# A new table of slots for five engine queues, with three products moved from GpSimd to VectorE

## Chip, cores and metric

The kernel runs on one core of one Trainium2 chip. The metric is the device time of one execution in microseconds (us), shown as the median of the runs listed; lower is better. The engines are called by the names of the profile: PE (TensorE), PEld (its weight loads), ACT (ScalarE), DVE (VectorE), POOL (GpSimd) and SP (SyncE, which only issues DMAs here).

## What is computed

Two layers, each a selective scan (Mamba) block and a feed-forward block, with residual sums, on x of 4 x 256 tokens x 256 channels; the scan's input comes from a context of 4 x 256 x 128.

```python
# scan block (z = layernorm(x), gates the output)
u = silu(conv4(in_proj(ctx)) + b);  dt_lo, Bm, Cm = split(x_proj(u))       # 8, 16, 16 rows
delta = softplus(dt_proj(dt_lo) + bias);  A = -exp(A_log)
state = state * exp(delta_t * A) + (delta_t * u_t) * B_t                   # over 256 steps, 16 states
y_t = sum_n state[n] * C_t[n];  x = x + (y + D * u) * silu(layernorm(x))
# feed-forward block, layer 0 (dense, 256 -> 1024 -> 256)
x = x + (silu(h @ wg.T) * (h @ wu.T)) @ wd.T          # h = layernorm(x)
# feed-forward block, layer 1 (8 experts of 176, the best 2 of each token)
w = softmax over the two largest of h @ gate_w, scattered to 8 columns
x = x + sum_e w[:, e] * ((silu(h @ w1[e]) * (h @ w3[e])) @ w2[e])
```

## The kernel before

**Work.** There are nine passes, each one layer of one batch element of 256 tokens. ORDER is layer 0 of elements 0 and 1 (passes 0, 1), layer 1 of both (2, 3), layer 0 of elements 2 and 3 (4, 5), layer 1 of element 2 (6), and layer 1 of element 3 in two halves of 128 tokens (7, 8). So passes 2, 3, 6, 7 and 8 have experts, and the others the dense feed-forward. A pass has eight scan blocks, two halves of the channels by four groups; there are 72, and block k belongs to pass k // 8.

**A scan block** goes through four engines. ACT writes the decay exp(delta A) into one of two PSUM tiles, hp[k % 2] (L847, four instructions). POOL multiplies the spread input by B into one of eight buffers of `ring` (L1184, `times_b`). DVE scans the two (L993). The product with C is made by DVE (L1000) or, where C_ON_POOL says so, by POOL (L1197): then the scan writes the ring buffer itself and frees hp at once. A hp tile takes the decay of block k+2 only after block k has left it. PE sums the states of four blocks into one half of a pass (L645, `sum_half`); `times_b` of block k waits for the sum that read the same buffer eight blocks earlier.

**After both sums of a pass:** DVE multiplies with the gate (L1017, `gate_y`; the gate itself is `gate_silu` on ACT, L872, with a table load ahead and one behind), PE turns the result (L655), DVE adds it to x (L1044) and takes statistics (L1022, L1027), POOL makes the normaliser (L1210 to L1218), ACT applies it (L881), PE turns it (L665), ACT keeps it (L891).

**Feed-forward.** In a dense pass PE multiplies with wg and wu in four groups (L691). In a pass with experts PE first makes the routing scores (L675), DVE picks the two best (L1087 to L1098) and makes the weights `wtok` (L1108 to L1116), and PE multiplies with w1 and w3 in groups of 352 columns (L696). ACT takes the tanh (L906), DVE makes silu from it (L1057). The product of silu and the other branch, `hidden`, is made by DVE straight from PSUM (L1067 dense, L1072 experts), or, where HIDDEN_ON_POOL says so, by POOL (L1204) from an SBUF copy `upc` that ACT makes first (L915 dense, L921 experts, the latter with the routing weight multiplied in, so it waits for wtok). PE turns the hidden tiles of experts (L707; ACT keeps them, L931) and multiplies with the last weight (L716 dense, L727 experts); DVE adds to x (L1082). The dense product L716 walks the hidden tiles in pairs and waits before each pair.

**Order.** Each of the five queues is a program of its own, in a fixed order; nothing is chosen at run time. SLOT gives each step of each kind a number, its slot; the queues walk the slots upward and issue what is theirs, steps of one slot in the order of the kinds in SLOT:

```python
def schedule():
    at = {}
    for kind, slots in SLOT.items():
        for index, slot in zip(indices(kind), slots, strict=True):
            if used(kind, *index):
                at.setdefault(slot, []).append((kind, *index))
    return at
```

DVE's scan of block k stands at slot 8k, its product with C at 8k + 4, fixed by TICK = 4; ACT's decays go with them. All other steps stand where SLOT puts them. An instruction waits on semaphores for what it reads and for the buffer that it writes, and everything behind it on its engine waits with it. The PSUM banks for products (`gen0` to `gen2`, and the hp tiles before and after the scans) are given out by `bank_uses`, which reads the slots too.

## Time and profile before

| | us |
|---|---|
| three runs | 366.01, 367.1, 370.63 |
| median | 367.1 |
| the profiled execution | 371.45 |
| its span in the trace | 368.6 |
| PE busy | 322.0 (87%) |
| DVE busy | 287.1 (78%) |
| POOL busy | 273.8 (74%) |
| ACT busy | 262.2 (71%) |
| mean granted clock of PE | 0.949 of full |

The profiled execution's own time is 2.85 us more than its span. A timeline row is one run of like instructions on one engine: its start, its length, the engine, the line, the operation, what it writes and reads, how many; in brackets, how long the engine stood idle before it, and which instruction's end let it go on.

### The profile page before, as it was taken

What the parts mean: (1) busy time and instruction counts of PE and PEld (TensorE: products, weight loads), DVE (VectorE), ACT (ScalarE), POOL (GpSimd) and SP (SyncE); (2) the same over time, 40 slices, a digit from 0 to 9 for tenths busy, and PEclk for the clock granted to TensorE, in tenths of its full rate; (3) what the DMA queues carried; (4) which work ended last, traced back from release to release, by engine and by line L of the source; (5) the groups of instructions that cost most, each with busy time, mean ns of one, the idle gap of its engine ahead of it and who ended that gap; (6) DMA issues with size and microseconds to landing.
All of it is one profiled execution on the core that took longest, in us unless ns stands there. A gap on an engine that the chain in (4) does not pass through costs nothing.

```text
span 368.6 us, 5571 instructions
## 1 busy us (share of the span) xinstructions
PE 322.0 (87%) x1700; PEld 217.1 (59%) x1700; DVE 287.1 (78%) x402; ACT 262.2 (71%) x561; POOL 273.8 (74%) x212
## 2 busy tenths in 40 slices
PE   3877498649988989599889999999999999999996
PEld 2642143237666647345664667778877756776765
DVE  1170998899989979869998789989999779966130
ACT  2499998877756989868765889854687786743271
POOL 0117999999999999789974999999999467331211
PEclk9989599858999999889989999999999999999999
DMA  7369756963874530018332530078230114000000
GB/s 227 115 159 227 307 110 152 318 259 98 193 145 108 121 106 17 1 33 196 87 86 57 122 102 15 2 167 153 54 76 11 29 30 115 2 15 17 0 14 14
DMA packets 33437, 37.42 MB, mean 102 GB/s; under 512 B 3288, under 2 KB 31896, under 8 KB 32640
## 3 DMA queue, kind: packets, MB, share of 16 engines
q1 hardware_dynamic: 33120, 36.81, 38.7%
q10 hardware_dynamic: 288, 0.26, 0.3%
q8 instruction: 13, 0.21, 0.3%
q14 instruction: 16, 0.13, 0.1%
HBM read 18.97 MB, written 1.31 MB: 55 GB/s over the span
## 4 chain that ended last, share of the span: by engine, by line
PE 23%; POOL 19%; issue 8%; DVE 4%; ACT 4%; POOLq 0%; ACTq 0%; DVEq 0%
POOL ring L1184 9%; PE gen L696 8%; PE gen L727 4%; POOL ring L1197 4%; PE hp L696 3%; POOL hid L1204 3%; PE yps L645 2%; PE gen L716 2%; DVE ring L993 1%; ACT upc L921 1%; ACT hp L847 1%; POOL rstd L1213 1%; POOL val L508 1%; POOL val L503 1%; POOL val L518 1%
## 5 line engine op out<-in xcount | busy, mean ns | idle before, releaser
L1184 POOL TENSOR_TENSOR ring<-spread,bcrep 128x1024 f32<-128x1024 f32 (+2 forms) x72 | 151.4, 2118 | 4.5 <-DMA spread<-val 3.7
L847 ACT ACTIVATE hp<-spread,par 128x256 f32<-128x256 f32 (+2 forms) x288 | 115.5, 443 | 25.0 <-DVE ring L1000 16.3
L993 DVE TENSOR_TENSOR_SCAN hp<-hp,ring 128x1024 f32<-128x1024 f32 (+2 forms) x53 | 104.3, 1968 | 3.5 <-POOL ring L1184 2.0
L696 PE MATMUL gen<-w,xnt 128*128 128x352 f32 x216 | 74.1, 484 | 6.5 <-ACT upc L921 4.1
L1204 POOL TENSOR_TENSOR hid<-th,upc 128x352 f32<-128x352 f32 (+1 forms) x25 | 26.2, 1052 | 47.5 <-ACT upc L921 27.8
L696 PEld LDWEIGHTS gen<-w,xnt 128*128 128x128 f32 x216 | 39.7, 195 | 32.1 <-ACT upc L921 6.2
L1000 DVE TENSOR_TENSOR ring<-hp,bcrep 128x1024 f32<-128x1024 f32 (+1 forms) x53 | 56.0, 1057 | 0.8
L993 DVE TENSOR_TENSOR_SCAN ring<-hp,ring 128x1024 f32<-128x1024 f32 x19 | 43.3, 2282 | 3.9 <-ACT hp L847 3.9
L1197 POOL TENSOR_TENSOR ring<-ring,bcrep 128x1024 f32<-128x1024 f32 x19 | 44.7, 2356 | 0.0
L613 PE MATMUL gen<-ctxt,hid 128*128 128x512 f32 (+1 forms) x64 | 31.7, 658 | 12.9 <-DVE hid L1123 7.7
L727 PE MATMUL gen<-w,hid 128*128 128x256 f32 x176 | 39.9, 381 | 0.1
L645 PE MATMUL yps<-ring,par 128*32 128x256 f32 (+1 forms) x576 | 34.4, 382 | 2.4 <-POOL ring L1197 1.7
L727 PEld LDWEIGHTS gen<-w,hid 128*128 128x128 f32 x176 | 32.7, 190 | 6.3 <-ACT hid L931 1.0
L691 PE MATMUL gen<-xnt,wg 128*128 128x256 f32 x128 | 31.8, 400 | 1.8 <-ACT xnt L891 1.8
L691 PE MATMUL gen<-xnt,wu 128*128 128x256 f32 x128 | 31.1, 392 | 1.1 <-DVE th L1057 1.1
L613 PEld LDWEIGHTS gen<-ctxt,hid 128*128 128x128 f32 x64 | 15.1, 243 | 28.2 <-issue 27.1
L716 PE MATMUL gen<-wd,hid 128*128 128x256 f32 x128 | 28.9, 381 | 1.6 <-POOL hid L1204 0.8
L645 PEld LDWEIGHTS yps<-ring,par 128*32 128x32 f32 x576 | 18.5, 116 | 18.8 <-issue 13.5
L1057 DVE SCALAR_TENSOR_TENSOR th<-th,gen 128x352 f32<-128x352 f32 (+1 forms) x41 | 23.5, 577 | 7.2 <-ACT th L906 6.8
L691 PEld LDWEIGHTS gen<-xnt,wg 128*128 128x128 f32 x128 | 24.8, 199 | 7.1 <-ACT xnt L891 2.7
L691 PEld LDWEIGHTS gen<-xnt,wu 128*128 128x128 f32 x128 | 24.6, 196 | 7.3 <-issue 2.4
L906 ACT ACTIVATE th<-gen 128x352 f32<-128x352 f32 (+1 forms) x41 | 20.6, 507 | 11.3 <-PE gen L696 7.9
(118 smaller groups left out, 399.3 us busy)
## 6 DMA issues: line engine op xcount, KB each, us to landing
spread<-val SPq DMA_DIRECT2D x112, 128.0 KB, 2.3
bcrep<-bc_rows SPq DMA_DIRECT2D x32, 256.0 KB, 6.5
w<-w_t SPq DMA_DIRECT2D x3, 1408.0 KB, 8.7
spread<-val SPq DMA_DIRECT2D x32, 64.0 KB, 2.0
xs<-x SPq DMA_DIRECT2D x2, 512.0 KB, 7.5
wg<-w_gate_t SPq DMA_DIRECT2D x1, 1024.0 KB, 5.1
wu<-w_up_t SPq DMA_DIRECT2D x1, 1024.0 KB, 6.9
wd<-w_down_t SPq DMA_DIRECT2D x1, 1024.0 KB, 9.0
```

Of the source, the lines that this page charges most:

```text
L613: last = nc.tensor.matmul(ps[:, 0:L * nb], wconv[:, lay * HV + h, k, :], ctxt[:, b0:b0 + nb, k:k + L], start=(k == 0), stop=(k == DC - 1))
L645: last = nc.tensor.matmul(yps[GC * g:GC * (g + 1), h, 0:k], sely, states(ring[:, (NG * n + g) % NR], p, k)[:, m, :], start=False, stop=(m ...
L691: last = nc.tensor.matmul(ps[:, a * L:(a + 1) * L], w[:, k, (2 * j + a) * P:(2 * j + a + 1) * P], tokens(p)[:, k, :], start=(k == 0), stop ...
L696: last = nc.tensor.matmul(ps[:, 0:EC], tokens(p)[:, k, i * P:(i + 1) * P], w[:, k, EC * c:EC * (c + 1)], start=(k == 0), stop=(k == KX - 1))
L716: last = nc.tensor.matmul(ps[:, t * DX:(t + 1) * DX], hid[:, p % 2, k, t * P:(t + 1) * P], wd[:, k, :], start=(k == 0), stop=(k == HID // ...
L727: last = nc.tensor.matmul(ps[:, 0:DX], hidt[t][:, k, :], w2[:, k, :], start=(k == 0), stop=(k == NK - 1))
L847: ins = nc.scalar.activation(states(hp[k % 2][:], p, n)[:, m, :], spread[:, g, 0, h, 0:n], ACT.Exp, scale=aneg[:, a:a + 1])
L993: nc.vector.tensor_tensor_scan(by_b if c_on_pool(k) else tile, tile, by_b, 0.0, ALU.mult, ALU.add)\
L1000: nc.vector.tensor_tensor(states(ring[:, k % NR], p, step_of(p)), states(hp[k % 2][:], p, n)[:, :, n - step_of(p):n], rows_bc(p, 1), ALU.m ...
L1184: ins = nc.gpsimd.tensor_tensor(to, spread[:, g, 1, h, 0:n].unsqueeze(1).to_broadcast([P, NM, n]), rows_bc(p, 0), ALU.mult)
L1197: nc.gpsimd.tensor_tensor(tile, tile, rows_bc(p, 1), ALU.mult)\
L1204: nc.gpsimd.tensor_tensor(hidden_cols(p, j), buffer(th, first_group(p) + j, p), buffer(upc, pool_groups(p, j) - 1, p), ALU.mult).then_inc( ...
```

## The change

No code changes, only three tables of numbers. SLOT gets new numbers throughout (two of its first lines stand below); HIDDEN_ON_POOL and C_ON_POOL lose entries.

```diff
 HIDDEN_ON_POOL = ((0, 0, 1, 1),
                   (0, 1, 1, 0),
-                  (1, 1, 1, 1, 1, 0, 0, 1),
+                  (1, 1, 0, 1, 1, 0, 0, 1),
                   (1, 0, 1, 0, 0, 0, 0, 1),
                   (1, 0, 1, 1),
-                  (0, 0, 1, 1),
+                  (0, 0, 0, 1),
...
-             (1, 0, 1, 0, 1, 0, 0, 0),
+             (0, 0, 1, 0, 1, 0, 0, 0),
              (1, 0, 0, 0, 1, 1, 1, 0),
-             (0, 0, 1, 0, 0, 0, 0, 1),
-             (1, 0, 0, 1, 0, 1, 0, 0))
+             (1, 0, 1, 0, 0, 1, 0, 1),
+             (1, 0, 0, 1, 0, 0, 0, 0))
...
-    "make_a": (-134,),
-    "constants": (-49,),
+    "make_a": (-115,),
+    "constants": (-78,),
```

In words: the third hidden group of pass 2 (experts, 352 columns) and the third of pass 5 (dense, 512 columns) go from POOL to DVE, and with them their two `upc` copies on ACT fall away (one L921 pair, one L915). The product with C of block 40 (the first of pass 5) goes from POOL to DVE. The entries of C_ON_POOL for passes 7 and 8 change nothing, since `c_on_pool` leaves these passes out. The order of SP's DMAs is the same. ACT has two table loads fewer in the whole program, both near its end.

On POOL, the stretch that begins with the product with C of block 21 (pass 2); `ring` is `times_b`, `hid` the hidden product of pass 1 (its groups 1 and 2), and L1210 to L1218 a normaliser. Before:

```order
L1197 TENSOR_TENSOR ring<-ring,bcrep 128x1024
L1184 TENSOR_TENSOR ring<-spread,bcrep 128x1024
L1204 TENSOR_TENSOR hid<-th,upc 128x512 x2
L1184 TENSOR_TENSOR ring<-spread,bcrep 128x1024 x4
L1210 TENSOR_TENSOR ve<-mv,eps 128x2
L1213 TENSOR_TENSOR rstd<-ve,half 128x2
L1215 TENSOR_TENSOR nmean<-mv,minus 128x2
L1218 TENSOR_TENSOR shift<-nmean,rstd 128x2
```

After, the like stretch:

```order
L1197 TENSOR_TENSOR ring<-ring,bcrep 128x1024
L1204 TENSOR_TENSOR hid<-th,upc 128x512
L1184 TENSOR_TENSOR ring<-spread,bcrep 128x1024 x4
L1204 TENSOR_TENSOR hid<-th,upc 128x512
L1210 TENSOR_TENSOR ve<-mv,eps 128x2
L1213 TENSOR_TENSOR rstd<-ve,half 128x2
L1215 TENSOR_TENSOR nmean<-mv,minus 128x2
L1218 TENSOR_TENSOR shift<-nmean,rstd 128x2
```

The second hidden product of pass 1, which stood right behind the first, now stands behind four rings.

On DVE, from the weights of the first routing (pass 2, `wtok`) on; hp is scanned in place, L1017 is `gate_y` of pass 3's first half. Before:

```order
L1116 TENSOR_TENSOR wtok<-m 128x16
L993 SCALAR_TENSOR_TENSOR hp<-hp,ring 128x1024
L1000 TENSOR_TENSOR ring<-hp,bcrep 128x1024
L1057 SCALAR_TENSOR_TENSOR th<-th,gen 128x352
L1017 TENSOR_TENSOR sz<-yps,sz 128x256
L993 SCALAR_TENSOR_TENSOR hp<-hp,ring 128x1024
```

After:

```order
L1116 TENSOR_TENSOR wtok<-m 128x16
L1027 BN_AGGR mv<-bns 128x2 x2
L1057 SCALAR_TENSOR_TENSOR th<-th,gen 128x352
L993 SCALAR_TENSOR_TENSOR hp<-hp,ring 128x1024
L1000 TENSOR_TENSOR ring<-hp,bcrep 128x1024
L993 SCALAR_TENSOR_TENSOR hp<-hp,ring 128x1024
L1057 SCALAR_TENSOR_TENSOR th<-th,gen 128x352
L1000 TENSOR_TENSOR ring<-hp,bcrep 128x1024
L1072 SCALAR_TENSOR_TENSOR hid<-th,wtok,gen 128x176 x2
L1017 TENSOR_TENSOR sz<-yps,sz 128x256
L993 SCALAR_TENSOR_TENSOR hp<-hp,ring 128x1024
```

Before, one scan stands between `wtok` and `gate_y`; now two do, and `gate_y` has one scan, one product with C and one hidden product (L1072, the one taken from POOL) more ahead of it.

On ACT, the same place: L847 is the decays, L921 the copies `upc` that wait for `wtok`, L872 `gate_silu` with a table load on each side. Before:

```order
L906 ACTIVATE th<-gen 128x352
L847 ACTIVATE hp<-spread,par 128x256 x2
L921 ACTIVATE upc<-gen,wtok 128x176 x2
L847 ACTIVATE hp<-spread,par 128x256 x2
L872 ACT_TABLE_LOAD
L872 ACTIVATE sz<-xs,shift,rstd 128x256 x2
L874 ACT_TABLE_LOAD
L921 ACTIVATE upc<-gen,wtok 128x176 x2
L906 ACTIVATE th<-gen 128x352
L847 ACTIVATE hp<-spread,par 128x256 x4
```

After:

```order
L921 ACTIVATE upc<-gen,wtok 128x176 x2
L847 ACTIVATE hp<-spread,par 128x256 x4
L861 ACTIVATE yps<-u,par 128x256 x2
L921 ACTIVATE upc<-gen,wtok 128x176 x2
L847 ACTIVATE hp<-spread,par 128x256 x4
L906 ACTIVATE th<-gen 128x352
L872 ACT_TABLE_LOAD
L872 ACTIVATE sz<-xs,shift,rstd 128x256 x2
L874 ACT_TABLE_LOAD
L847 ACTIVATE hp<-spread,par 128x256 x2
```

The second `upc` now stands ahead of `gate_silu` and of its two table loads, and more decays go ahead of them too.

## Rows read from the trace of the kernel before

**Rows 1.** Stretches: their length, busy time of each engine, PE clock, DMA share, GB/s.

```profile
37.00:100.00 63.00, 48.72 (x239) 27.37 (x241) 59.52 (x46) 53.38 (x108) 61.79 (x35) 0.81 0.69 204
100.00:144.00 44.00, 39.50 (x228) 28.48 (x218) 40.66 (x43) 33.40 (x67) 43.53 (x32) 1.00 0.49 110
144.00:160.00 16.00, 11.44 (x54) 6.21 (x56) 12.86 (x28) 13.65 (x24) 13.32 (x11) 0.79 0.01 2
160.00:180.00 20.00, 17.58 (x101) 9.92 (x91) 18.46 (x19) 15.20 (x39) 18.35 (x13) 1.00 0.48 111
180.00:200.00 20.00, 18.61 (x101) 12.57 (x102) 17.78 (x33) 11.05 (x28) 12.93 (x11) 0.91 0.43 100
200.00:240.00 40.00, 39.11 (x210) 26.29 (x209) 35.10 (x42) 34.49 (x72) 39.78 (x24) 1.00 0.23 56
240.00:280.00 40.00, 39.40 (x238) 32.00 (x240) 36.61 (x37) 26.07 (x59) 39.69 (x27) 1.00 0.49 106
280.00:330.00 50.00, 49.06 (x317) 35.91 (x310) 44.21 (x85) 35.98 (x104) 28.89 (x40) 1.00 0.13 35
330.00:368.00 38.00, 34.12 (x172) 23.94 (x171) 11.10 (x42) 14.89 (x29) 4.77 (x8) 1.00 0.03 11
```

**Rows 2.** Timeline of PE: start, length, line, operation, [idle before, who ended it].

```profile
136.51 7.17 PE L716 MATMUL gen<-wd,hid 128*128 128x256 f32 x32 [0.78 <-DVE xs L1044]
...
150.34 1.45 PE L696 MATMUL gen<-w,xnt 128*128 128x352 f32 x4 [0.31 <-DVE th L1057]
155.00 2.72 PE L696 MATMUL gen<-w,xnt 128*128 128x352 f32 x4 [3.21 <-ACT upc L921]
157.65 3.15 PE L645 MATMUL yps<-ring,par 128*32 128x256 f32 x32
...
177.77 1.93 PE L645 MATMUL yps<-ring,par 128*32 128x256 f32 x32 [0.30 <-POOL ring L1197]
```

**Rows 3.** Timeline of ACT around the first routing.

```profile
154.25 0.71 ACT L921 ACTIVATE upc<-gen,wtok 128x176 f32<-128x176 f32 x2 [1.45 <-DVE wtok L1116]
...
155.73 1.28 ACT L872 ACT_TABLE_LOAD   x1
...
162.27 0.71 ACT L921 ACTIVATE upc<-gen,wtok 128x176 f32<-128x176 f32 x2 [2.85 <-issue]
```

**Rows 4.** Timeline of DVE: the first routing, and one of each moved operation.

```profile
154.05 2.29 DVE L993 TENSOR_TENSOR_SCAN hp<-hp,ring 128x1024 f32<-128x1024 f32 x1
...
160.88 0.42 DVE L1017 TENSOR_TENSOR sz<-yps,sz 128x256 f32<-128x256 f32 x1 [2.86 <-PE yps L645]
161.22 2.29 DVE L993 TENSOR_TENSOR_SCAN hp<-hp,ring 128x1024 f32<-128x1024 f32 x1
...
163.84 1.21 DVE L1000 TENSOR_TENSOR ring<-hp,bcrep 128x1024 f32<-128x1024 f32 x1
...
172.20 0.70 DVE L1072 SCALAR_TENSOR_TENSOR hid<-th,wtok,gen 128x176 f32<-128x176 f32 x2 [0.34 <-PE gen L696]
...
245.94 0.68 DVE L1067 SCALAR_TENSOR_TENSOR hid<-th,gen 128x512 f32<-128x512 f32 x1
```

**Rows 5.** Timeline of POOL: rings of the start, pass 1's hidden tiles, both routings.

```profile
30.07 13.89 POOL L1184 TENSOR_TENSOR ring<-spread,bcrep 128x1024 f32<-128x1024 f32 x6 [2.17 <-DMA spread<-val]
...
128.80 2.50 POOL L1204 TENSOR_TENSOR hid<-th,upc 128x512 f32<-128x512 f32 x2
131.25 9.34 POOL L1184 TENSOR_TENSOR ring<-spread,bcrep 128x1024 f32<-128x1024 f32 x4
...
155.12 0.93 POOL L1204 TENSOR_TENSOR hid<-th,upc 128x352 f32<-128x352 f32 x1 [2.52 <-ACT upc L921]
...
165.66 0.93 POOL L1204 TENSOR_TENSOR hid<-th,upc 128x352 f32<-128x352 f32 x1 [1.59 <-ACT upc L921]
...
175.27 2.36 POOL L1197 TENSOR_TENSOR ring<-ring,bcrep 128x1024 f32<-128x1024 f32 x1
...
198.45 0.93 POOL L1204 TENSOR_TENSOR hid<-th,upc 128x352 f32<-128x352 f32 x1 [6.47 <-ACT upc L921]
```

More of the change, by code:

```diff
@@ L160 @@
-    "seed_y": (-59, 102, 154, 222, 278, 342, 420, 459, 551),
-    "sum_half": (51, 72, 86, 129, 174, 210, 235, 266, 281, 306, 337, 380, 412, 435, 487, 504, 592, 638),
-    "gate_y": (51, 75, 124, 128, 185, 197, 230, 265, 317, 332, 366, 381, 443, 451, 498, 518, 591, 699),
-    "gate_stats": (-112, -28, 157, 217, 420, 478),
-    "gate_aggr": (-111, -28, 170, 217, 425, 479),
-    "gate_power": (-120, -95, 163, 210, 444, 483),
-    "gate_silu": (-97, -45, 183, 228, 438, 486),
-    "turn_y": (72, 131, 212, 268, 315, 385, 453, 553, 662),
@@ new lines @@
+    "constants": (-78,),
+    "conv": (-108, -85, -74, -68, -37, -30, 0, 25, 54, 57),
+    "conv_silu": (-105, -103, -92, -67, -47, -37, 31, 51, 55, 65),
+    "conv_u": (-65, -24, 43, 54, 61, 64),
+    "project_x": (-84, -15, -7, 146, 285),
+    "keep_x": (-102, -45, 40, 158, 308),
+    "project_dt": (-84, -12, 68, 192, 286),
+    "dt_abs": (-102, 6, 68, 198, 312),
+    "dt_exp": (-102, 13, 68, 203, 312),
+    "dt_more": (18, 18, 69, 203, 318),
+    "dt_ln": (-102, 20, 92, 213, 334),
+    "lost": (-110, -43, 75, 217, 330),
@@ new lines @@
+    "gate_y": (62, 65, 123, 130, 181, 194, 239, 263, 300, 327, 380, 387, 450, 452, 512, 520, 613, 745),
+    "gate_stats": (-121, -77, 155, 216, 437, 475),
+    "gate_aggr": (-112, -77, 166, 223, 437, 476),
+    "gate_power": (-124, -123, 147, 227, 434, 476),
+    "gate_silu": (-94, -48, 180, 239, 440, 486),
+    "turn_y": (69, 115, 199, 259, 306, 397, 465, 572, 752),
+    "add_y": (69, 132, 194, 271, 335, 393, 456, 530, 746),
+    "ffn_stats": (70, 140, 197, 271, 336, 396, 457, 547, 747),
+    "ffn_aggr": (71, 143, 199, 271, 337, 403, 465, 551, 773),
@@ new lines @@
+    "ffn_power": (47, 133, 205, 261, 338, 411, 466, 763, 807),
+    "ffn_norm": (76, 148, 204, 280, 350, 405, 469, 625, 706),
+    "turn_x": (69, 145, 206, 264, 337, 423, 474, 602, 793),
+    "keep_xt": (83, 156, 215, 284, 352, 421, 476, 652, 736),
+    "route": (210, 268, 475, 639, 800),
+    "top2": (216, 284, 476, 608, 791),
+    "route_exp": (218, 288, 484, 666, 743),
+    "route_w": (221, 290, 483, 676, 797),
+    "gate": (79, 88, 100, 107, 153, 157, 174, 184, 208, 212, 220, 231, 232, 244, 253, 261, 268, 269, 279, 282, 291,
+             301, 302, 324, 360, 369, 385, 407, 427, 427, 440, 447, 482, 482, 489, 498, 510, 512, 528, 570, 635, 640,
+             659, 669, 806, 810, 810, 810),
@@ new lines @@
+    "hidden": (110, 115, 116, 129, 174, 174, 193, 193, 229, 237, 238, 244, 247, 251, 261, 288, 290, 293, 306, 308,
+               327, 332, 334, 355, 383, 384, 388, 405, 438, 445, 450, 462, 479, 487, 489, 493, 509, 515, 520, 622,
+               688, 700, 769, 778, 799, 808, 810, 810),
+    "turn_h": (252, 255, 256, 256, 262, 264, 295, 297, 313, 344, 346, 377, 507, 507, 523, 539, 575, 593, 710, 734,
+               746, 810, 810, 810),
+    "keep_h": (259, 259, 264, 268, 272, 285, 327, 328, 337, 355, 360, 378, 496, 496, 518, 521, 547, 566, 684, 698,
+               715, 812, 812, 812),
@@ L203 @@
+    "down": (128, 140, 204, 205, 262, 289, 329, 418, 420, 424, 466, 469, 581, 599, 774, 813),
+    "add_down": (153, 215, 283, 322, 349, 404, 424, 474, 605, 654, 786, 816),
 }
```

70 lines of the change are left out of this document (19 added, 51 removed), and 12 rows, old and new, of the table SLOT.

## Prediction

> **What bounds the kernel now.** I read the page's busy shares first, then busy time by stretches, then the waits, then the timelines where the waits are long. No engine is full over the whole span, so a share of the span decides nothing; the stretches do [rows 1]. From 37 to 144 POOL is busy 61.79 of 63 us and 43.53 of 44: the scans go as fast as POOL makes rings, and what matters there is how much work stands on POOL before a step, not where a short step stands on another engine. From 200 on PE is busy 39.11 of 40, 39.40 of 40 and 49.06 of 50 us, and 34.12 of the last 38, which are a queue of products behind the last scan. There, whatever lead PE has goes to the end, and little more can be gained: the idle time of PE from 200 to 330 is 0.89 + 0.60 + 0.94 = 2.43 us. In between, from 144 to 200, no engine is full: PE is busy 11.44 of 16 and POOL 13.32 of 16, then 17.58 and 18.35 of 20, then 18.61 and 12.93 of 20. Time is lost in this middle part, and this is where the change can act.
>
> What is lost there can be read as a knot. ACT copies `upc` as soon as `wtok` is there at 154.25 [rows 3]; PE had waited 3.21 us for it, and then ran at the lower clock: four records of L696 took 2.72 us where four took 1.45 before, and the sum of the first half of pass 3 took 3.15 where the next one takes 1.93 [rows 2]. The mean granted clock of 144 to 160 is 0.79 of full [rows 1], a mixture of the two levels, 1.2 and 2.4 GHz. DVE has `gate_y` in its order ahead of the next scan; it waited 2.86 us for that late sum, so that two scans start 7.17 us apart (154.05 and 161.22) [rows 4]. ACT went into the table load of `gate_silu` at 155.73 and made its next `upc` only at 162.27 [rows 3]; POOL waited for `upc` 2.52 and 1.59 us [rows 5]. The second knot is the next routing: POOL stood 6.47 us before 198.45 [rows 5].
>
> **The change, part by part.**
>
> *Work.* POOL loses a product with C, 2.36, and hidden products of 352 and 512 columns, 0.93 and 2.50 / 2 = 1.25 [rows 5]: 4.54 us. DVE takes 1.21 + 0.70 + 0.68 = 2.59 us [rows 4]. ACT loses the copies, 0.71 [rows 3] and one like it. Only the 0.93 falls before 200 and in the knot. The rest falls where PE is the full one, so I count it as nothing there: PE's own queue covers it, down to the 2.43 us that PE stands idle. DVE's 2.59 is covered as well, since DVE has 40 - 35.10 and 40 - 36.61, that is 8.29 us free from 200 to 280 [rows 1]. Without that cover it would cost its 2.59.
>
> *Start and first layer.* Steps of ACT and PE change places here: two decays fall behind a normaliser with its two table loads (1.28 each, the length of the row at 155.73 [rows 3]). That can put four early scans back by at most the decays' delay, for which I take 1.5 us as an estimate, one table load and a little. POOL has as much work as before up to block 16 and is full, so it takes this back: 0, with 1.5 as the far end.
>
> *Pass 1's hidden product behind four rings.* Up to this instruction POOL now has three rings more: it ended at 128.80 + 2.50 = 131.3, and will end at about 131.3 + 3 x 9.34 / 4 = 138.3 [rows 5]. Before PE's third pair of L716 stand four of the sixteen steps of the first tile, 8 of 32 records, a quarter of 7.17, so that it starts at 136.51 + 1.8 = 138.3 [rows 2]. On these numbers the cover is exactly used up. PE reaches L716 a little earlier than before, since a project_x fills its wait for the layer norm, so PE will stand up to 2.5 us and end L716 0.3 to 1.3 us late. I take 0.3. What stands behind it is the routing of pass 2.
>
> *The first knot.* Now `upc` is ahead of `gate_silu` and its loads on ACT, and DVE has two scans ahead of `gate_y`. POOL has one hidden product fewer ahead of the product with C of block 31, and that product stands ahead of a ring where it stood behind one: 0.93 + 2.34 = 3.27 us less. It ran at 175.27 and its end let PE make the sum of the second half of pass 3 at 177.77 [rows 2, 5]. So 3.27 is what the order gives by itself. If POOL's two waits vanish too, it is 3.27 + 2.52 + 1.59 = 7.38. Both waits were for `upc`: the first hung on `wtok`, which does not come earlier, the second follows on the `upc` that was late behind the table loads, which is moved ahead of them. I take half of the 4.11: 3.27 + 2.05 = 5.3.
>
> *The second knot.* The same steps as before run from that sum to the hidden product at 198.45, with the same lengths. It comes earlier by the lead of the first knot; no more is counted.
>
> *Tail.* Two table loads fewer of 1.28 lie under PE's queue: 0.
>
> **Sum:** 5.3 - 0.3 = 5.0 us. The profiled execution took 371.45, so its like would take 366.4. It is 4.35 above the median of the runs, 367.1, and I take the same step off that: 362.1, rounded to 362.
>
> *A rule against it.* While POOL made six rings at 30.07 with DVE all but idle, one took 13.89 / 6 = 2.32 us; with DVE at work four took 9.34, or 2.34 each [rows 5], and in 200 to 240 POOL and DVE were busy 39.78 and 35.10 of the same 40 us [rows 1]. So work moved between them costs what it lasts, and no more. The Trainium skill, in Perfetto Trace Analysis, Optimizing Scalar/DVE Operations, says that the two share a read port, so that offloading between them might not help. The trace does not bear it out for these operations. By that rule, DVE's 2.59 us would come off the gain and the time would be 364.7, inside rival two below.
>
> **The rivals.** *One: the knots open wholly.* Both waits of POOL go (7.38 - 0.3 = 7.1), and the relief of POOL behind 200 gives half of PE's 2.43: 8.3 us, 358.8. For it: PE loses 1.27 + 1.22 us to the lower clock in the first knot alone [rows 2], which a shorter wait would give back. Against it: `wtok` comes when the routing comes, and the routing is not earlier. The Trainium skill (TensorE: Matmul & The Clock Gate, Part 1, What's actually happening) says that the slow clock is the default and activity releases it; the trace agrees, 1.00 in the stretch ahead and 0.79 where PE stood 3.21 us. By that rule the clock's 2.49 us would come back with the wait.
>
> *Two: the lead is eaten.* DVE becomes the one that is late behind 160, where it is busy 18.46 of 20 [rows 1], and its 2.59 counts; the 1.5 of the start stays. Then 5.0 - 2.59 - 1.5 = 0.9 us are left: 366.2. For it: 92% busy. Against it: 8.29 us free behind 200.
>
> *Three, on the other side: pass 1's hidden product comes late and brings the clock down before the routing.* PE stands 2.5 us in L716 and ends it 1.3 late, then runs the lower clock for the first expert products (1.27 and 1.22, the prices of [rows 2]); 3.8 us, and the orders of the first knot win nothing, because their `upc` is late by as much: 371. It decides at the start of the four rings: every us that they begin behind 129 is a us of PE's wait. Against it: before, PE fell to the lower clock behind a wait of 3.21, longer than this one.
>
> **How the numbers follow.** The forecast, with its own range from 371.45 - 7.4 and 371.45 - 3.3 + 1.5 on the median's scale, 359.7 to 365.3: 0.39. Rival one, 357 to 359.7: 0.24. Rival two, 365.3 to 368: 0.24. Rival three, 369 and above: 0.13. The range 356.5 to 369 leaves out most of rival three and a little below rival one. About 2%, 7.3 us, is what a measurement of this kernel can tell from no change: the limits are 359.8 and 374.4. Below lies rival one and a rim of the forecast, 0.28; above, a part of rival three with more mishaps, 0.08; between them 0.64.
>
> **What would show it.** The sum of the second half of pass 3 (second half: the eighth L645) begins near 172.8 instead of 177.77, with a POOL wait under 2 us before it; PE's busy time from 195 to 330 stays gapless; the second routing's hidden product on POOL comes near 193 instead of 198.45. Right for rival one: a granted clock near 1.00 between 144 and 160. Right for rival two: PE waits for DVE behind 200. Right for rival three: L716 of pass 1 with a wait for POOL's L1204 inside it, and a granted clock under 0.79 behind it. The forecast is wrong if the eighth sum is not earlier, or if it is and the last product does not follow.

## The result, and the profile after

The changed kernel is slightly slower. Its median is 370.55 us over 20 runs (366.97 to 371.72), that of the kernel before 368.79 over the 20 runs taken with them (365.46 to 371.17); the ratio is 1.0052, with a 95% interval of 1.0027 to 1.0076. The forecast of 362.0 us is missed by 8.6, and the range of 356.5 to 369.0 too. Of the 8.6, 1.7 lie in the base, 367.1, the median of three runs; the rest is a gain of 5.1 that did not come and a loss of 1.8. The prediction had named 2% as what a measurement can tell from no change; with these many runs a loss of about 1.8 us can be told.

Four of the 20 runs of the changed kernel lie at 366.97 to 367.98 us, below a gap (the others take 369.4 and more), and the first profiled one, 367.88, is one of them, so that the rows below are from a second profile of a usual execution, 371.21 us (*after*), beside a second profile of the kernel before, 368.79 us, which is its median (*before again*).

Stretches of after: length, busy time of each engine, PE clock, DMA share, GB/s, as in [rows 1].

```profile
144.00:160.00 16.00, 12.73 (x67) 7.65 (x69) 14.97 (x30) 11.89 (x28) 14.07 (x11) 0.89 0.01 2
...
200.00:240.00 40.00, 38.32 (x190) 26.07 (x192) 37.04 (x41) 33.56 (x69) 39.09 (x24) 1.00 0.27 64
...
280.00:330.00 50.00, 47.37 (x295) 34.66 (x288) 41.99 (x82) 34.73 (x101) 25.32 (x37) 1.00 0.13 32
```

Beside [rows 1]: the first knot (144 to 160) did improve, PE from 11.44 to 12.73 us and its clock from 0.79 to 0.89. What was to stay as it was behind 200 did not: PE is busy 38.32 of 40 us where it was 39.11, and 47.37 of 50 where it was 49.06.

Where the time went is read best at points where PE has done the same products in both kernels: the ends of certain last products. These are their rows on the timeline of PE (start, length, line, operation; in brackets the idle time before and who ended it), with the eighth sum of the routing's stretch and one row of L696. Before again:

```profile
136.23 7.17 PE L716 MATMUL gen<-wd,hid 128*128 128x256 f32 x32 [0.78 <-DVE xs L1044]
...
177.76 1.93 PE L645 MATMUL yps<-ring,par 128*32 128x256 f32 x32 [0.32 <-POOL ring L1197]
...
182.35 4.91 PE L727 MATMUL gen<-w,hid 128*128 128x256 f32 x22
...
205.97 5.01 PE L727 MATMUL gen<-w,hid 128*128 128x256 f32 x22
...
287.67 1.46 PE L716 MATMUL gen<-wd,hid 128*128 128x256 f32 x6
...
316.35 4.91 PE L727 MATMUL gen<-w,hid 128*128 128x256 f32 x22
...
359.33 4.91 PE L727 MATMUL gen<-w,hid 128*128 128x256 f32 x22
```

After:

```profile
136.32 1.99 PE L716 MATMUL gen<-wd,hid 128*128 128x256 f32 x8 [0.78 <-DVE xs L1044]
139.17 5.45 PE L716 MATMUL gen<-wd,hid 128*128 128x256 f32 x24 [0.85 <-POOL hid L1204]
...
154.45 4.19 PE L696 MATMUL gen<-w,xnt 128*128 128x352 f32 x8 [1.58 <-ACT upc L921]
...
174.31 1.93 PE L645 MATMUL yps<-ring,par 128*32 128x256 f32 x32
176.18 0.98 PE L707 MATMUL gen<-par,hid 128*128 128x128 f32 x7
177.00 1.35 PE L696 MATMUL gen<-w,xnt 128*128 128x352 f32 x4
...
181.05 4.99 PE L727 MATMUL gen<-w,hid 128*128 128x256 f32 x22
...
206.15 5.02 PE L727 MATMUL gen<-w,hid 128*128 128x256 f32 x22
...
287.75 1.89 PE L716 MATMUL gen<-wd,hid 128*128 128x256 f32 x8
...
318.35 5.02 PE L727 MATMUL gen<-w,hid 128*128 128x256 f32 x22
...
361.65 4.91 PE L727 MATMUL hp<-w,hid 128*128 128x256 f32 x22
```

Start plus length gives the ends, and the differences between ends give the pieces:

| piece, up to the end of | before again | after | difference |
|---|---|---|---|
| A: pass 1's last product (2nd L716) | 143.40 | 144.62 | +1.22 |
| B: first routing, to the last product of pass 2's first 128 tokens (1st L727) | 43.86 | 41.42 | -2.44 |
| C: second routing (pass 3's), to that of pass 2's other 128 tokens (2nd L727) | 23.72 | 25.13 | +1.41 |
| D: rest of pass 3, passes 4 and 5, to the 4th L716 | 78.15 | 78.47 | +0.32 |
| E: third routing, to that of pass 6's first 128 tokens (5th L727) | 32.13 | 33.73 | +1.60 |
| F: to the last L727 | 42.98 | 43.19 | +0.21 |
| together | 364.24 | 366.56 | +2.32 |

The medians differ by 1.76, the two spans by 2.3. So the knot that the change aimed at was loosened, and other places took more than that: in this pair of profiles the way to 144 us, the second routing and the third.

How far a piece of one profile can be trusted is seen from the profiles of all the kernels below. E can be: it is 33.72 or 33.73 us in all six with the new numbers there, and 32.13 or 32.14 in the ten whose numbers are the old ones from 340 on. C cannot. With the old numbers from pass 1's end to there it is 23.7 us in three profiles and 25.4 in three others, and the kernel before is among both, because the same eight L696, behind the same two waits of PE (0.38 and 0.77 us), run at 2.4 GHz in one profile and at 1.2 for a part in the other. Timelines of PE, the first profile of the kernel before, then before again:

```profile
189.99 4.17 PE L696 MATMUL gen<-w,xnt 128*128 128x352 f32 x8
```

```profile
189.99 2.61 PE L696 MATMUL gen<-w,xnt 128*128 128x352 f32 x8
```

With the new numbers C is 25.06 to 25.14 in six profiles, none with the lower clock in it, and 26.71 in a seventh, where the clock fell at L727. So the new second routing costs 1.4 us against one profile of the kernel before and nothing against the other (25.35). A holds chance too: the first scan begins anywhere from 35.1 to 37.8 us, and at 35.07 and 37.60 in the two profiles of the changed kernel.

### The profile page after: what moved, and what is told of

It is laid out like the page before. It is cut to its first block and busy times, and to the rows that moved or that the text cites. A ratio compares the mean times of both kernels' runs of the same rounds, so it can differ in the third digit from the quotient of the medians.

```text
span 366.1 us, 5565 instructions
## 1 busy us (share of the span) xinstructions
PE 315.2 (86%) x1700; PEld 213.6 (58%) x1700; DVE 291.6 (80%) x406; ACT 258.3 (71%) x556; POOL 269.4 (74%) x209
## 5 line engine op out<-in xcount | busy, mean ns | idle before, releaser
L847 ACT ACTIVATE hp<-spread,par 128x256 f32<-128x256 f32 (+2 forms) x288 | 115.6, 443 | 18.5 <-DVE ring L1000 10.6
L993 DVE TENSOR_TENSOR_SCAN hp<-hp,ring 128x1024 f32<-128x1024 f32 (+2 forms) x54 | 106.6, 1974 | 2.4 <-ACT hp L847 2.3
L696 PE MATMUL gen<-w,xnt 128*128 128x352 f32 x208 | 70.1, 479 | 8.2 <-DVE th L1057 3.4
L1204 POOL TENSOR_TENSOR hid<-th,upc 128x352 f32<-128x352 f32 (+1 forms) x23 | 24.1, 1051 | 49.2 <-ACT upc L921 41.8
L696 PEld LDWEIGHTS gen<-w,xnt 128*128 128x128 f32 x208 | 38.1, 194 | 32.8 <-DVE th L1057 5.7
L1197 POOL TENSOR_TENSOR ring<-ring,bcrep 128x1024 f32<-128x1024 f32 x18 | 42.3, 2361 | 1.0 <-DVE ring L993 1.0
L993 DVE TENSOR_TENSOR_SCAN ring<-hp,ring 128x1024 f32<-128x1024 f32 x18 | 40.8, 2277 | 0.8 <-ACT hp L847 0.8
L613 PE MATMUL gen<-ctxt,hid 128*128 128x512 f32 (+1 forms) x64 | 28.2, 599 | 12.8 <-DVE hid L1123 7.4
L645 PE MATMUL yps<-ring,par 128*32 128x256 f32 (+1 forms) x576 | 31.4, 358 | 4.7 <-POOL ring L1197 2.6
L716 PE MATMUL gen<-wd,hid 128*128 128x256 f32 x128 | 29.1, 382 | 2.5 <-POOL hid L1204 1.7
L727 PE MATMUL gen<-w,hid 128*128 128x256 f32 x132 | 29.8, 382 | 0.1
L716 PEld LDWEIGHTS gen<-wd,hid 128*128 128x128 f32 x128 | 23.8, 190 | 6.5 <-POOL hid L1204 2.5
```

What stands on the lines that cost most here:

```text
L613: last = nc.tensor.matmul(ps[:, 0:L * nb], wconv[:, lay * HV + h, k, :], ctxt[:, b0:b0 + nb, k:k + L], start=(k == 0), stop=(k == DC - 1))
L645: last = nc.tensor.matmul(yps[GC * g:GC * (g + 1), h, 0:k], sely, states(ring[:, (NG * n + g) % NR], p, k)[:, m, :], start=False, stop=(m ...
L696: last = nc.tensor.matmul(ps[:, 0:EC], tokens(p)[:, k, i * P:(i + 1) * P], w[:, k, EC * c:EC * (c + 1)], start=(k == 0), stop=(k == KX - 1))
L716: last = nc.tensor.matmul(ps[:, t * DX:(t + 1) * DX], hid[:, p % 2, k, t * P:(t + 1) * P], wd[:, k, :], start=(k == 0), stop=(k == HID // ...
L727: last = nc.tensor.matmul(ps[:, 0:DX], hidt[t][:, k, :], w2[:, k, :], start=(k == 0), stop=(k == NK - 1))
L847: ins = nc.scalar.activation(states(hp[k % 2][:], p, n)[:, m, :], spread[:, g, 0, h, 0:n], ACT.Exp, scale=aneg[:, a:a + 1])
```

## Which part of the change costs what

**Repeats.** Both kernels once more, unchanged.

> The kernel before, unchanged, timed and profiled again. Theory A (an execution's time goes by how long the PE clock was at its lower level in it, and the two profiled executions are of different kinds): the ratio is 1.000 within 0.003, the executions spread over 365 to 371 us as before, a lower mean clock goes with a longer time, and this profile differs from the first one (span 368.6, clock 0.949) by us where the granted clock differs, with the same order of waits. Theory B (the two profiles can be compared as they are, the change made the execution shorter by 2.5 us and its median is longer by chance): span again 368 to 369 with clock 0.949.

> The changed kernel, unchanged, timed and profiled again. Theory A: ratio 1.002 to 1.008, three quarters of the executions near 370.5 at a mean clock of 0.954 to 0.958 and one quarter near 367.5 at 0.967 to 0.972; a profile of the common kind shows the low clock longer between 37 and 100 or 144 and 160, and then every sum from there on later by 2 to 4 us. Theory B: a ratio of 0.99 to 1.00, span near 366.

Measured: 368.73 (ratio 1.0007, 0.9975 to 1.0039) and 370.75 (1.0055, 1.0030 to 1.0081). The loss is real, and two runs of one kernel differ by nothing that would hide it.

**The start alone, and the rest alone.** The tables were cut at slot 96, where DVE scans block 12, the fifth of pass 1: early_slots takes the new number of a step only where its old and its new one lie below 96, late_slots only where not. Of 722 changed numbers early_slots has 111, late_slots the other 611 and the three moved products. One line of the table against the kernel before, for early_slots and then for late_slots:

```diff
-    "log": (-96, -22, 90, 212, 338),
+    "log": (-103, -14, 84, 212, 338),
```

```diff
-    "log": (-96, -22, 90, 212, 338),
+    "log": (-96, -22, 90, 224, 331),
```

> The kernel before with the new slots only where both the old and the new slot of a step lie under 96 (the start and the passes 0 and 1's scans). Theory C (the loss is in the start: two decays behind two table loads, the waits at the start of the scans): ratio 1.005 to 1.010. Theory D (the loss is behind 200, where the lead of the knots is given back): ratio 0.997 to 1.002. If the new start is better by itself, as the first four sums of the profile after are earlier by 1.5 to 4.2 us: ratio 0.99.

> The changed kernel with the old slots where both slots of a step lie under 96, so that only what comes later is changed, with the three moved products. Theory C (loss in the start): ratio 0.985 to 0.995, the knots' gain of 3 to 7 us alone. Theory D (loss behind 200): ratio 1.003 to 1.010, with the eighth sum early by 4 us or more and the last ones late.

Measured: early_slots 371.68 (1.0098, 1.0059 to 1.0138), late_slots 368.66 (1.0019, 0.9994 to 1.0044). Putting the old start back wins 1.3 us by the ratios (1.0055 less 1.0019) and 2.1 by the medians; the two intervals overlap. In early_slots a ring of the second pass is late for its data as well (POOL waits 1.80 us for it, 0.41 before again), a seam of the cut, so its 1% is not all the start's. In the profiles the new start costs something only in some executions: counted from the first scan, pass 1's last product ends 105.9 to 107.1 us later in nine profiles with the old start, and 106.2, 107.0, 107.3, 108.5 and 109.0 us later in five with the new one.

**Is it the two decays behind the table loads?** early_decays is early_slots with the step whose two table loads stand ahead of them at its old number. It is the logarithm of the softplus (`dt_ln`, L809); the prediction calls it a normaliser:

```diff
-    "dt_ln": (-102, 20, 92, 216, 335),
+    "dt_ln": (-102, 30, 92, 216, 335),
```

> The run with early slots alone, with the table load of the start's softplus (L809 on ACT) put back behind the decays of block 5, where the kernel before has it. Theory S (the loss of the early slots comes from the decays of block 4 standing behind two table loads; scan 4 starts 13.0 us behind scan 0 instead of 12.3): scan 4 back at 12.3, ratio 1.004 to 1.007 instead of 1.0098. If POOL takes the decays' delay back, as the prediction said, and the loss comes later: ratio 1.008 to 1.011.

Measured: 373.28 (1.0138, 1.0090 to 1.0186). The fifth scan came earlier (11.6 us behind the first, where it is 13.0 in after), and the kernel did not become faster. The reason that the prediction gave for a costly start is not borne out, as far as this cut can tell (the seam is in it, and L809 itself comes later). None stands in its place: why the new start costs, where it does, is open.

**The first knot alone.** first_knot has the old start and the new numbers from 96 to 264 only, with the one product of pass 2 moved to VectorE; both_knots goes on to 330. The lines shown are the same in both.

```diff
-                  (1, 1, 1, 1, 1, 0, 0, 1),
+                  (1, 1, 0, 1, 1, 0, 0, 1),
...
-    "log": (-96, -22, 90, 212, 338),
+    "log": (-96, -22, 90, 224, 338),
```

> The kernel before with the new slots only between 96 and 264 (from pass 1's feed-forward to the first routing and what hangs on it) and with the one hidden product of pass 2 moved to DVE; start, second routing and tail are the old ones. Theory K (the first knot is won at equal work on PE, 2.2 us from the turn ahead of the routing to the end of the first expert down product, and the rest of the order gives it back): ratio 0.990 to 0.996, the end of that product 40 to 41.5 us behind the end of pass 1's dense down product instead of 43.6, and this lead kept to the end. Theory N (the knot's lead is only PE work put off to later): ratio 0.999 to 1.003.

> As the run with the first knot alone, but with the new slots up to 330, so that the second routing (pass 3) has its new order too. Theory K: 1.4 us of the lead are given back between the end of the first and of the second expert down product, because DVE has no idle time left there and PE waits for its silu: ratio 0.995 to 1.000, DVE busy over 19 of 20 us between 160 and 180. Theory L (the second routing only shows the lower PE clock or not, as in the two profiles before the change, 25.4 and 23.7 us for the same piece): the same ratio as with the first knot alone.

Measured: first_knot 368.04 (0.9981, 0.9953 to 1.0008), both_knots 371.86 (1.0085, 1.0054 to 1.0116). In both_knots PE stands 2.47 us before an L707 at 217.32, at the seam, and runs the L696 behind it at the lower clock, so its time says nothing on the second knot; its piece C does, 25.12 us as in after, with the old start. first_knot is the cleanest look at what the change was for. Its piece B is 40.33, 3.5 shorter than before again, and its piece C is 25.62, 1.9 longer. Its timelines of PE, and of DVE and POOL:

```profile
153.22 2.63 PE L696 MATMUL gen<-w,xnt 128*128 128x352 f32 x8 [1.58 <-ACT upc L921]
...
186.64 4.30 PE L696 MATMUL gen<-w,xnt 128*128 128x352 f32 x8
```

```profile
188.68 1.38 DVE L1098 CAST tif<-tix 128x4 f32<-128x4 uint32 x1
```

```profile
187.69 2.34 POOL L1197 TENSOR_TENSOR ring<-ring,bcrep 128x1024 f32<-128x1024 f32 x1
```

In the first knot the same L696 takes 2.63 us here and 4.19 in after, behind the same wait of 1.58: at 2.4 GHz here and at 1.2 for a part of it there. It is not the order that decides this: after_old_455 (below), which has the numbers of after up to there, takes 2.63 too, behind the same wait. In the second routing it is the other way: eight L696 take 4.30, behind waits of 0.59 and 0.77, where before again needs 2.61. Since the kernel before did the same in one of its two profiles, that is no price of first_knot's order either. Of the 3.5 us that B is shorter in this profile, the median of the runs shows 0.7, by the ratio, with an interval that includes no change.

**The moved products alone.** moved_only leaves every number as it was but one (the moved product of pass 2 must stand a little later), and moves all three products.

```diff
-             (1, 0, 1, 0, 1, 0, 0, 0),
+             (0, 0, 1, 0, 1, 0, 0, 0),
...
-    "hidden": (..., 225, 226, 228, ...),
+    "hidden": (..., 225, 238, 228, ...),
```

> The kernel before with its old slots, and only the three products moved from POOL to DVE (pass 2's third hidden product stands 12 slots later on DVE than it stood on POOL, since DVE makes it from PSUM). If POOL's relief of 4.5 us counts, ratio 0.988 to 0.995. If it counts only where it stands ahead of the routing (0.93 us), 0.997 to 1.000. If DVE's 2.6 us count, 1.003 to 1.007.

Measured: 375.93 (1.0204, 1.0161 to 1.0248). The moved hidden product of pass 5 is late on VectorE at its old place: in the timeline of PE the second part of L716 waits for it.

```profile
287.39 5.45 PE L716 MATMUL gen<-wd,hid 128*128 128x256 f32 x24 [2.52 <-DVE hid L1067]
```

So the move of products was no gain by itself; with the new order it costs little (piece D, +0.32). The profiled execution, 372.51, is the fastest of the six, so what else the median has lost is not seen.

**The third routing.** late_old_tail is late_slots with the old numbers from 467 on, after_old_455 is after with the old ones from 455 on. A piece of the table that is common to both:

```diff
-    "times_b": (..., 476, 495, 499, ...),
+    "times_b": (..., 485, 496, 511, ...),
```

> The run with late slots again, but with the old slots from 467 on (pass 6 and the two halves behind it). Theory T (pass 6 in its new order costs 1.6 us on PE, seen as 33.7 instead of 32.1 us from the end of pass 5's down product to the end of pass 6's first): ratio lower than that of the late slots by 0.003 to 0.005, about 0.998, and that piece back at 32 us. If the 1.6 us come from the earlier state of the buffers and not from the order: the ratio stays at 1.002.

> The changed kernel with the old slots from 455 on (12 slots earlier than the run with the old tail: the normaliser and the routing of pass 6 with what stands ahead of them are old too). Theory T2 (the 1.6 us of pass 6 come from its normaliser standing behind a ring on POOL, PE's wait for xnt 1.19 instead of 0.77 us, and from hidden products that come late): the piece from the end of pass 5's down product to the end of pass 6's first at 32.1 to 32.5 us instead of 33.7, ratio 1.001 to 1.003. If the cause stands further ahead: 33.2 us as with the old tail from 467 on, ratio 1.004.

Measured: late_old_tail 369.18 (1.0022, 0.9994 to 1.0050), after_old_455 369.43 (1.0020, 0.9989 to 1.0050). The first gives no gain over late_slots, the second wins 1.3 us by the ratios against after, with intervals that overlap. The two differ in the start and in the numbers from 455 to 467, and take the same time, so that in this pair the new start is not seen to cost. Timelines of PE in the third routing, after and then after_old_455:

```profile
291.28 1.06 PE L675 MATMUL gen<-par,xnt 128*128 128x8 f32 x8 [1.19 <-ACT xnt L891]
...
299.90 4.01 PE L696 MATMUL gen<-w,xnt 128*128 128x352 f32 x12 [0.33 <-ACT upc L921]
...
305.05 5.00 PE L696 MATMUL gen<-w,xnt 128*128 128x352 f32 x16 [0.27 <-DVE hid L1072]
...
313.43 0.63 PE L707 MATMUL gen<-par,hid 128*128 128x128 f32 x4 [0.76 <-DVE hid L1072]
```

```profile
289.29 1.06 PE L675 MATMUL gen<-par,xnt 128*128 128x8 f32 x8 [0.77 <-ACT xnt L891]
...
306.74 2.63 PE L696 MATMUL gen<-w,xnt 128*128 128x352 f32 x8 [0.33 <-DVE hid L1072]
```

Four waits of 2.55 us in after against two of 1.10, where before again has one of 0.77. 2.55 less 0.77 is 1.78, and piece E is 1.60 longer. With the old numbers from 455 on E is 32.72.

## What the two mechanisms are

**Pass 1's hidden product.** In after PE waits for it in L716, 0.85 us at 139.17, as rival three said it would if the four rings came late. The test puts the product back ahead of the four rings, in first_knot and in after:

```diff
-    "hidden": (110, 115, 116, 129, 174, 174, 193, ...),
+    "hidden": (110, 115, 116, 129, 174, 174, 181, ...),
```

> The run with the first knot alone, with pass 1's second hidden product on POOL put back ahead of the four rings. Theory H (those rings cost 1.1 us: from the end of the second sum of pass 2 to the end of pass 1's dense down product it is 9.2 us in the kernel before and 10.3 in every kernel with the four rings): that piece back at 9.2 us, ratio 0.993 to 0.997, the best so far. If the four rings went ahead for a reason (the scans behind them need them): the piece at 9.2, but the first routing's piece longer by as much, ratio 0.998 as with the first knot alone.

> The changed kernel with the same hidden product put back ahead of the four rings and nothing else. Theory H: the piece at 9.2 instead of 10.3 us and a ratio of 1.002 to 1.004 instead of 1.0055. If it is only moved into the first knot: ratio 1.005 to 1.006.

Measured: 372.05 (1.0102, 1.0062 to 1.0142) and 373.08 (1.0142, 1.0105 to 1.0180), 4.5 and 3.2 us worse, by the ratios, than without it. Timeline of PE in first_knot_hid:

```profile
136.31 0.66 PE L655 MATMUL gen<-par,sz 128*128 128x128 f32 x4 [2.05 <-DVE sz L1017]
137.75 10.17 PE L716 MATMUL gen<-wd,hid 128*128 128x256 f32 x32 [0.78 <-DVE xs L1044]
```

POOL stands 0.83 us for `th` ahead of the product, the four rings come later, the scan waits 2.04 us for one of them, `gate_y` stands behind that scan, and PE, after 2.05 us of waiting, runs L716 at the lower clock for a part of its length: 10.17 us where it is 7.17 (8.86 in after_hid, behind the same wait). The place behind four rings is right with the rest of the new order.

It has its price there all the same. Timelines of DVE and PE, the first scan and the sixth sum, before again and then after:

```profile
37.18 2.29 DVE L993 TENSOR_TENSOR_SCAN ring<-hp,ring 128x1024 f32<-128x1024 f32 x1 [3.27 <-ACT hp L847]
...
132.31 1.93 PE L645 MATMUL yps<-ring,par 128*32 128x256 f32 x32
```

```profile
37.60 4.47 DVE L993 TENSOR_TENSOR_SCAN ring<-hp,ring 128x1024 f32<-128x1024 f32 x2 [0.81 <-ACT hp L847]
...
132.40 1.93 PE L645 MATMUL yps<-ring,par 128*32 128x256 f32 x32
```

Piece A's +1.22 falls into three parts: the first scan begins 0.42 later, the chance named above; from there to the end of the sixth sum it is 96.73 us against 97.06, 0.33 less; and from there to the end of L716 it is 10.29 against 9.16, 1.13 more, with the wait of 0.85 in it. So in this pair the product, and not the start, makes A longer. What the earlier rings win pays for it: with them and the old start the sixth sum ends 95.6 to 96.9 us behind the first scan (five profiles), with the old order 97.1 to 97.8 (four). In first_knot L716 ends at 143.38, before again at 143.40.

**VectorE behind POOL.** The second routing of after has a row that is nowhere in [rows 4]. Timelines of DVE and POOL, after:

```profile
189.79 2.32 DVE L1098 CAST tif<-tix 128x4 f32<-128x4 uint32 x1
192.03 2.29 DVE L993 TENSOR_TENSOR_SCAN hp<-hp,ring 128x1024 f32<-128x1024 f32 x1
...
196.14 0.18 DVE L1116 TENSOR_TENSOR wtok<-m 128x16 f32<-128x16 f32 x1
```

```profile
187.42 4.67 POOL L1184 TENSOR_TENSOR ring<-spread,bcrep 128x1024 f32<-128x1024 f32 x2
197.31 0.93 POOL L1204 TENSOR_TENSOR hid<-th,upc 128x352 f32<-128x352 f32 x1 [5.22 <-ACT upc L921]
```

Before again, the same places, DVE and POOL, with the first routing's POOL row and TENSOR_SCALAR ahead:

```profile
151.06 1.29 DVE L1108 TENSOR_SCALAR s<-e 128x2 f32<-128x2 f32 x1
...
188.95 2.29 DVE L993 TENSOR_TENSOR_SCAN hp<-hp,ring 128x1024 f32<-128x1024 f32 x1
...
192.02 0.17 DVE L1098 CAST tif<-tix 128x4 f32<-128x4 uint32 x1
...
195.07 0.18 DVE L1116 TENSOR_TENSOR wtok<-m 128x16 f32<-128x16 f32 x1
```

```profile
149.97 2.36 POOL L508 TENSOR_TENSOR val<-val 128x1024 f32<-128x1024 f32 x1
...
191.05 0.93 POOL L1204 TENSOR_TENSOR hid<-th,upc 128x352 f32<-128x352 f32 x1
196.81 0.93 POOL L1204 TENSOR_TENSOR hid<-th,upc 128x352 f32<-128x352 f32 x1 [4.83 <-ACT upc L921]
```

A cast of 128 x 4 takes 0.17 us where POOL has no big product running, and 2.32 where two rings stand on POOL: it ends at 192.11, the rings at 192.09. In first_knot it takes 1.38 and ends at 190.06, POOL's product at 190.03. The TENSOR_SCALAR of two columns takes 0.16 in the second routing, and 1.29 in the first, where L508 runs until 152.33; it ends at 152.35. Each of them ends 0.02 to 0.03 us behind a POOL product, whatever time it began; so do all 34 such long ones in the 18 profiles. That is a wait, not work. In after it stands ahead of `wtok` in the second routing: the scores (L675) begin 1.16 us earlier than before again (187.91 and 189.07), `wtok` ends 1.07 later (196.32 and 195.25). POOL stops at nearly the same time in both, at 191.98 and 192.09. What the new order changed is on VectorE: the scan that stood ahead of the scores (188.95 to 191.24) now stands behind the cast (192.03), so the cast comes early, into the middle of the rings, and waits, and the scan, 2.29 long, then lies between it and the TENSOR_SCALAR. So the lock's 2.15 us are not the whole of what holds `wtok` back.

The Trainium skill (SBUF — State Buffer, Who interferes with whom) has this rule: copy, cast and tensor_scalar can take the pair of ports that VectorE shares with GpSimd, the pair is a lock, and the other side is blocked for the whole of an instruction. The rows agree in the kinds of instruction and in the ends, for products of 128x352 and more; a cast beside a product of 128x2 took 0.17 (L1213, before again). The scans and products that the prediction looked at do not wait so: a ring takes 2.32 with VectorE all but idle and 2.34 with it at work [rows 5].

Three runs test what the lock is worth. after_ring_late puts the second of the two rings behind the hidden product (one number, 290 to 291); after_no_index takes the cast away, since the masks compare the scores with the two largest themselves, not their indices (MAX_INDEX and CAST are left out, the outputs stay); before_log_late moves L508 behind the hidden product in the kernel before.

```diff
-    "times_b": (..., 289, 290, 296, ...),
+    "times_b": (..., 289, 291, 296, ...),
```

```diff
-                    ins = nc.vector.max_index(tix[:, t, :], top[:, t, :], lg[:, t, :])
-                nc.vector.tensor_copy(tif[:, 0:n], tix[:, 0:n, 0:2]).then_inc(routed, 1)
+                ins.then_inc(routed, 1)
...
-  nc.vector.tensor_scalar(m1[:, t, :], sml, tif[:, t, 0:1], p1[:, t:t + 1], ALU.is_equal, ALU.mult)
+  nc.vector.tensor_scalar(m1[:, t, :], lg[:, t, :], top[:, t, 0:1], p1[:, t:t + 1], ALU.is_equal, ALU.mult)
```

```diff
-    "log": (-96, -22, 90, 212, 338),
+    "log": (-96, -22, 90, 213, 338),
```

> The changed kernel with one ring product of POOL (block 37) put behind the hidden product that waits for the second routing, so that POOL is idle while DVE picks the experts. Theory P (a CAST or TENSOR_SCALAR of DVE that meets a product of POOL waits until it ends): L1098 of the second routing at 0.17 instead of 2.32 us, the piece from the first to the second expert down product at 23.0 to 24.0 instead of 25.1 us, ratio 1.000 to 1.003. Theory Q (DVE is full there and the CAST only waits for its place): the piece stays at 25 us and the ratio at 1.005, or is worse since the ring is late.

> The changed kernel without the search for the two places and the CAST (L1096, L1098): the masks compare the scores themselves with the two largest, which gives the same weights unless two scores are equal. Theory P: without the CAST the first TENSOR_SCALAR of the weights is what can meet a POOL product; if it meets none, the second routing's piece falls to 23 to 24 us and the ratio to 0.996 to 1.001, 0.6 us of it because five instructions are gone. Theory Q: 0.6 us for each of the first two routings at most, ratio 1.002 to 1.004.

> The kernel before with L508 on POOL put behind the hidden product that waits for the first routing. In the trace of before the first TENSOR_SCALAR of the weights (L1108) took 1.29 us in the first routing, where it met L508, and 0.16 in the second. Theory P: L1108 at 0.16, wtok 1.1 us earlier, the piece up to the first expert down product at 42.5 to 43 instead of 43.6 to 43.9 us, ratio 0.995 to 0.999, unless the val chain behind L508 is late by as much. Theory Q: L1108 stays at 1.29.

Measured: 372.65 (1.0100, 1.0067 to 1.0133), 369.68 (1.0031, 1.0002 to 1.0060) and 369.07 (1.0008, 0.9981 to 1.0034). Timelines of after_ring_late, DVE, POOL and PE:

```profile
188.52 0.17 DVE L1098 CAST tif<-tix 128x4 f32<-128x4 uint32 x1
...
197.25 2.30 DVE L993 TENSOR_TENSOR_SCAN hp<-hp,ring 128x1024 f32<-128x1024 f32 x1 [1.82 <-ACT hp L847]
```

```profile
194.79 9.28 POOL L1184 TENSOR_TENSOR ring<-spread,bcrep 128x1024 f32<-128x1024 f32 x4
```

```profile
201.62 1.45 PE L696 MATMUL gen<-w,xnt 128*128 128x352 f32 x4 [1.72 <-DVE th L1057]
...
205.84 7.50 PE L727 MATMUL gen<-w,hid 128*128 128x256 f32 x22
```

The lock is gone with the ring (0.17 again), as expected of it, and yet the kernel is slower, 372.65 against 370.75 by the medians (the intervals of the ratios overlap): the scan of block 37 waits for this ring (its row names ACT, but its decay had ended at 192.53; the ring, the first of the four, ended at 197.15), PE waits 1.72 us for a `th` behind that scan and then runs L727 at the lower clock, 7.50 where it is 5.02. Piece C is 28.57. The lock was the price of a ring that is needed. Without the cast and with the ring in its place, piece C is 23.37 in after_no_index, 1.8 less, about 0.6 of it the length of the instructions left out; PE's three waits for `th` there (0.39, 0.57 and 0.31) are gone. The ratio falls from 1.0055 to 1.0031, 0.9 us. The intervals overlap, so the mechanism is shown by the rows and its worth, 1 to 2 us, only by profile and trend. In the first routing the wait only changed its place: L1108, beside L508, takes 1.80 us, where after has 0.83 and a cast of 0.51. Timelines of before_log_late, DVE and PE:

```profile
150.58 0.16 DVE L1108 TENSOR_SCALAR s<-e 128x2 f32<-128x2 f32 x1
```

```profile
165.81 2.71 PE L696 MATMUL gen<-w,xnt 128*128 128x352 f32 x4 [3.16 <-DVE th L1057]
```

Here the first routing's `wtok` comes 1.15 us earlier, counted from the end of pass 1's L716, the sum of the first half runs at full clock (1.93, where [rows 2] have 3.15), and 11 us later PE stands 3.16 us and falls to the lower clock there. The knot did not open; it moved, and the time is the same.

**The best of it.** first_knot without the indices:

> The run with the first knot alone (ratio 0.998), without the search for places and the CAST. Theory P: its second routing, whose CAST took 1.38 us beside a POOL product, gets 1.2 + 0.6 us shorter, and the later routings 0.5 each where they bind: ratio 0.990 to 0.996, better than both kernels. Theory Q: 0.996 to 0.998.

Measured: 367.76 (0.9970, 0.9946 to 0.9995). It is the only kernel here whose whole interval lies below no change, by 1.1 us at its middle. That the indices left out gave it anything over first_knot is not shown: its pieces B to F are those of first_knot to 0.03 us (C is 25.62), and the 0.6 us that its profile is ahead lie in A, before any routing. Its eight L696 take 4.30 as well, so in these two profiles the clock, and not the cast, is what the second routing costs.

## Why the prediction was wrong

**The step that failed is the one from the eighth sum to the end.** The prediction took 5.3 us at the sum of the second half of pass 3, and gave them to the end because PE is full from there. The first half of it came true: counted from the end of pass 1's L716, the eighth sum starts after 29.69 us in after and after 34.36 before again, 4.67 less (in the clock of the trace 174.31 against 177.76). POOL's waits up to there fell from 4.34 to 2.33 us, 2.0 less; the half of 4.11 that was chosen is 2.05. That the half fits is luck: the waits for `upc`, which the prediction halved, are all gone, and two others came, 1.78 us for VectorE's BN_AGGR, which now stands behind `wtok`, and 0.55 for `th`. But behind that sum stand seven L707 and four L696 that stood ahead of it before. From the sum's end to the end of L727, PE needs 9.80 us in after and 7.57 before again: 2.23 of the lead were work put off. At equal work the knot gives 2.44, not 5.3. The prediction's own sign of being wrong came true: the sum is earlier and the last product does not follow. A marker in one engine's queue measures a gain only if the same work stands ahead of it in both kernels; the order of the two queues, which shows this, was at hand.

**The second knot was counted as "the same steps, with the same lengths".** Neither was the same: the cast took 2.32 instead of 0.17, and a scan stood inside the chain. Piece C grew by 1.41 against before again, and by nothing against the first profile of the kernel before, where the clock fell. The product on POOL that was to come near 193 came at 197.31 (196.81 before again; 198.45 in the first profile).

**"Tail: 0" looked only at table loads.** The new numbers of the third routing cost 1.60 us in piece E by four short waits, none over 1.19. PE's queue there was taken for gapless, and so nothing in it was costed.

**The start, 0 with a far end of 1.5**, is not settled. Undoing it won 1.3 to 2.1 us in one pair of kernels and nothing in the other; in this pair of profiles the way from the first scan to the sixth sum is 0.33 shorter. The mechanism named for the far end is not borne out.

**Pass 1's hidden product** waits as said, 0.85 us, and costs 1.13 between the sixth sum and the end of L716: inside the 0.3 to 1.3 that were given, and 0.8 more than the 0.3 that was taken. What pays for it, a sixth sum that the earlier rings bring forward, the prediction did not see. Rival three, built on it, did not happen in after; it did in first_knot_hid, by another wait.

**The rule against it** was weighed on the wrong rows. The prediction tested it on rings and scans, found 2.32 and 2.34, and put it aside for "these operations". The Trainium skill (Perfetto Trace Analysis, Optimizing Scalar/DVE Operations) speaks in the same sentence of an exclusive lock, held by an operation of VectorE that takes two ports; the prediction took only the shared port from it. In [rows 4], which begin at 154.05, the small operations of the routing were left out; the 1.29 of L1108, beside 0.16 for the same instruction 44 us later, stood in the trace of before.

**The chances.** Rival three, at 371 with a chance of 0.13, has the time that came, and not the mechanism. Rival two has the manner, a lead that is eaten, and its sign, waits of PE for DVE's hidden products behind 200 (0.27 and 0.76 in E, none before again), but not DVE's 2.59 us, and it left 0.9 of the lead. In this pair of profiles pieces A, C, D, E and F were costed at or near nothing; their sum is 1.22 + 1.41 + 0.32 + 1.60 + 0.21 = 4.76, twice the gain of 2.44. Each had a small bound, and the range took one at a time.

**What stays open.** Why the new start costs, where it does; why one wait of 1.58 us is followed by the lower clock in after and not in after_old_455, which is the same kernel up to there; and why undoing the start and the tail together (late_old_tail, 1.0022) wins no more than the start alone (1.0019).

## What to carry to other kernels

Compare two orders at points where the engine has done the same work; a step that comes earlier because others were put behind it is no lead. When 722 places change at once, the places that were not the aim are a cost to be counted, as in the third routing, where PE stood once before and stands four times after. Take more than one profile of each kernel: one routing of the kernel before differs by 1.6 us between two of them. And look at the shortest instructions of a chain that everything waits for: one that takes ten times its usual length beside a busy GpSimd may be waiting for a lock, which is moved by moving the GpSimd product, if that product has anywhere to go.

## What was not expected of the hardware

- Small casts and scalar operations on VectorE were held until a GpSimd product had ended: 0.17 us became 2.32, 1.38 or 0.51, 0.16 became 1.29, and each ended 0.02 to 0.03 us behind the product. Scans beside the same products kept their 2.29.
- A stop of PE can cost twice. Behind waits of 2.05 and 0.78 us L716 took 10.17 us for 7.17, and behind one of 1.72 us L727 took 7.50 for 5.02, by the lower of the two clock levels for a part of their length. It does not always do so: behind 1.58 us the same eight L696 took 4.19 in after and 2.63 in after_old_455, and behind 0.38 and 0.77 they took 4.17 and 2.61 in the two profiles of the kernel before. The Trainium skill (TensorE: Matmul & The Clock Gate, Part 1, What's actually happening) says that the slow clock is the default and activity releases it; the rows here agree, and show that the same stop is followed by the slow clock in one execution and not in another.
